# First-layer attention scores: two 64-row products on two key copies in place of two 128-row products on four

## What was changed

KM has two copies. Copy 0 holds heads 0 and 2 and zeros elsewhere, copy 1 heads 1 and 3; the factors for this are sums of columns of the head mask, made by GpSimd. ACT writes copy 0 and DVE copy 1. A score product now takes only 64 of the partitions, 0 to 63 for heads 0 and 1 and 64 to 127 for heads 2 and 3, and writes the same bank and columns as before. Both score products are issued first, then both mask products.

```diff
--- before.py
+++ after.py
@@ -410,7 +410,8 @@
 
             XR = sbi("XR", [P, T0, D])
             XN = sbi("XN", [P, T0, D])
-            KM = sbi("KM", [P, NH0, PADC])
+            KM = sbi("KM", [P, 2, PADC])
+            alternate = sbi("alternate", [P, 2])
             QT = sbi("QT", [P, PADC])
             V = sbi("V", [P, T0 + 1, D])
             masks = sbi("masks", [P, 3, 2, KW], BF16)
@@ -460,6 +461,7 @@
                     pool.memset(zeros[:, :], 0.0).then_inc(pool_init, 1)
 
                     pool.wait_ge(loaded_a, 48)
+                    pool.tensor_tensor(alternate[:, :], w("headmask")[:, 0:2], w("headmask")[:, 2:4], ALU.add).then_inc(cast, 1)
                     pool.tensor_copy(idb[:, :], ident).then_inc(cast, 1)
                     pool.tensor_copy(ones_b[:, :], w("ones3")).then_inc(cast, 1)
                     for n in range(2):
@@ -469,8 +471,8 @@
                         pool.wait_ge(cast, casts.add(ins))
 
                     casts = Count(cast)
-                    casts.n = 4
-                    pool.wait_ge(cast, 4)
+                    casts.n = 5
+                    pool.wait_ge(cast, 5)
 
                     b1 = w("b1row")
                     pool.wait_ge(pool_init, 4)
@@ -515,14 +517,13 @@
                         normalise(k)
                         if k + 2 < len(GROUPS):
                             statistics(k + 2)
-                    dve.wait_ge(loaded_a, 48)
+                    dve.wait_ge(cast, 1)
                     for j in range(5):
                         dve.wait_ge(qk_ready, 2 * j + 2)
                         n = NB if j < 4 else PADC - 4 * NB
-                        dve.wait_ge(k_out, 2 * (j + 1))
-                        for h in (2, 3):
-                            dve.tensor_scalar(KM[:, h, NB * j:NB * j + n], ps[:, 4 + j % 2, 0:n],
-                                              w("headmask")[:, h:h + 1], None, ALU.mult).then_inc(k_out_dve, 1)
+                        dve.wait_ge(k_out, j + 1)
+                        dve.tensor_scalar(KM[:, 1, NB * j:NB * j + n], ps[:, 4 + j % 2, 0:n],
+                                          alternate[:, 1:2], None, ALU.mult).then_inc(k_out_dve, 1)
                     for j in (1, 3):
                         dve.wait_ge(v_ready, j + 1)
                         dve.tensor_copy(V[:, 4 * j:4 * j + 4, :], ps[:, 6 + j % 2, :].rearrange("p (t d) -> p t d", d=P)).then_inc(v_out_dve, 1)
@@ -548,9 +549,10 @@
                         act.wait_ge(qk_ready, 2 * j + 1)
                         act.activation(QT[:, NB * j:NB * j + n], ps[:, 2 + j % 2, 0:n], ACT.Copy).then_inc(q_out, 1)
                         act.wait_ge(qk_ready, 2 * j + 2)
-                        for h in (0, 1):
-                            act.activation(KM[:, h, NB * j:NB * j + n], ps[:, 4 + j % 2, 0:n], ACT.Copy,
-                                           scale=w("headmask")[:, h:h + 1]).then_inc(k_out, 1)
+                        if j == 0:
+                            act.wait_ge(cast, 1)
+                        act.activation(KM[:, 0, NB * j:NB * j + n], ps[:, 4 + j % 2, 0:n], ACT.Copy,
+                                       scale=alternate[:, 0:1]).then_inc(k_out, 1)
 
                     deviations(0)
                     deviations(1)
@@ -588,8 +590,8 @@
                         pe.wait_ge(xt_ready, j + 1)
                         if j >= 2:
                             pe.wait_ge(q_out, j - 1)
-                            pe.wait_ge(k_out, 2 * (j - 1))
-                            pe.wait_ge(k_out_dve, 2 * (j - 1))
+                            pe.wait_ge(k_out, j - 1)
+                            pe.wait_ge(k_out_dve, j - 1)
                         pe.matmul(ps[:, 2 + j % 2, 0:n], w("wqT"), XT[:, NB * j:NB * j + n], start=True, stop=True).then_inc(qk_ready, 1)
                         pe.matmul(ps[:, 4 + j % 2, 0:n], w("wkT"), XT[:, NB * j:NB * j + n], start=True, stop=True).then_inc(qk_ready, 1)
 
@@ -628,7 +630,7 @@
             with nc.Block() as block:
                 @block.tensor
                 def _(pe):
-                    pe.wait_ge(cast, 4)
+                    pe.wait_ge(cast, 5)
                     for s in range(T0 + 2):
                         t, g, l = s, s - 1, s - 2
                         if t < T0:
@@ -637,10 +639,11 @@
                                 pe.wait_ge(q["pta_out"], t)
                                 pe.wait_ge(q["ptb_out"], t)
                             for k in range(2):
-                                dst = ps[:, SB[k], 0:2 * KW]
-                                pe.matmul(dst, QT[:, NPM + P * t:NPM + P * (t + 1)],
-                                          KM[:, 2 * k:2 * k + 2, P * t:P * t + KW], start=True, stop=False)
-                                ins = pe.matmul(dst, idb[:, :], masks[:, m, :, :], start=False, stop=True)
+                                rows = slice(P // 2 * k, P // 2 * (k + 1))
+                                pe.matmul(ps[:, SB[k], 0:2 * KW], QT[rows, NPM + P * t:NPM + P * (t + 1)],
+                                          KM[rows, :, P * t:P * t + KW], start=True, stop=False)
+                            for k in range(2):
+                                ins = pe.matmul(ps[:, SB[k], 0:2 * KW], idb[:, :], masks[:, m, :, :], start=False, stop=True)
                             ins.then_inc(q["s_ready"], 1)
                         if 0 <= g < T0:
                             if g:
```

## What the kernel has to compute

```python
q = (x_in @ wq.T).reshape(B, S, h, dh).transpose(0, 2, 1, 3)      # h = 4, dh = 32
k = (x_in @ wk.T).reshape(B, S, h, dh).transpose(0, 2, 1, 3)
v = (x_in @ wv.T).reshape(B, S, h, dh).transpose(0, 2, 1, 3)
mask = (j <= i) & (j > i - WINDOW)
logits = jnp.einsum('bhqd,bhkd->bhqk', q, k) / np.sqrt(dh)
logits = jnp.where(mask, logits, NEG)
attn = jax.nn.softmax(logits, axis=-1)
out = jnp.einsum('bhqk,bhkd->bhqd', attn, v)
```

## Baseline

| what | before |
|---|---|
| median of the runs | 940.39 us |
| the profiled execution: its own time / its span | 942.2 us / 940.1 us |
| mean granted clock of PE | 0.905 |
| PE busy, 60 to 100 us (inside the loop) | 39.68 of 40 us |
| DVE, ACT, POOL busy there | 24.62, 17.61, 8.47 us |
| granted clock there / at 40 to 50 us | 1.00 / 0.73 |
| L641, score products: busy, records, mean | 29.1 us, 68, 511 ns |
| L643, mask products: busy, records, mean | 11.5 us, 34, 338 ns |
| L552, key copies by ACT, 512 columns: mean | 684 ns |
| L524, key copies by DVE, 512 columns: mean | 747 ns |
| L687, first products with V, on four column groups: mean of a record | 293 ns |
| L753, row maxima by DVE: mean of one of two | 553 ns |
| half-clock step: first L641 starts 46.24 us, next step's | 58.12 us |
| same step: second L641 starts 48.00 us, its mask product | 49.28 us |

### Its profile

One profiled execution on the slowest core, in us unless ns is written; L12 is line 12 of the kernel. 1 busy time (PEld: TensorE's weight loads), 2 busy tenths in 40 slices (PEclk: granted clock), 3 DMA queues, 4 the chain that ended last, 5 costly groups with the idle time before them and its releaser, 6 DMA issues. The chain is left out here.

```text
span 940.1 us, 15903 instructions
## 1 busy us (share of the span) xinstructions
PE 765.7 (81%) x5742; PEld 365.4 (39%) x5759; DVE 595.1 (63%) x1206; ACT 517.7 (55%) x1137; POOL 170.6 (18%) x261
## 2 busy tenths in 40 slices
PE   2799999979844899987270599999999999999644
PEld 1456565644322677764130023232323232332421
DVE  4556566552456233466750979898989898992286
ACT  1634344424532444462230078888888788889564
POOL 3011222220017601407231000000001110000010
PEclk9999999999955899999585589999999999999958
DMA  9600000000021331202223100111010101000001
GB/s 314 182 1 1 1 1 1 1 1 1 0 84 46 124 93 41 65 27 78 86 83 104 49 30 8 47 41 61 27 74 24 76 25 63 2 2 2 1 0 45
DMA packets 32028, 44.99 MB, mean 48 GB/s; under 512 B 3488, under 2 KB 26656, under 8 KB 30032
## 3 DMA queue, kind: packets, MB, share of 16 engines
q1 hardware_dynamic: 29248, 37.75, 11.6%
q0 software_dynamic: 2560, 4.41, 1.7%
q10 hardware_dynamic: 144, 1.81, 0.5%
HBM read 31.43 MB, written 12.32 MB: 47 GB/s over the span
## 5 line engine op out<-in xcount | busy, mean ns | idle before, releaser
L1833 DVE TENSOR_REDUCE sa_NM<-ps 128x1 f32<-128x1024 f32 x256 | 301.0, 1217 | 62.2 <-PE ps L1716 60.0
L1796 ACT ACTIVATE sa_PR<-ps 128x512 f32<-128x512 f32 x512 | 270.2, 599 | 50.0 <-PE ps L1734 48.2
L1734 PE MATMUL ps<-sa_QS,sa_KS 75*32 75x512 bf16 x2048 | 158.8, 386 | 10.2 <-DMA sa_QS<-sa_MT 7.8
L1745 PE MATMUL ps<-sa_PR,sa_VG 128*32 128x512 f32 x1024 | 133.3, 596 | 0.3 <-ACT sa_PR L1796 0.2
L1715 PE MATMUL ps<-sa_KS,sa_QS 64*128 64x512 bf16 x256 | 94.3, 407 | 41.0 <-PEq L1414 27.7
L1716 PE MATMUL ps<-sa_KH,sa_QH 64*128 64x512 bf16 x256 | 94.3, 407 | 0.0
L1734 PEld LDWEIGHTS ps<-sa_QS,sa_KS 75*32 75x32 bf16 x2048 | 43.8, 94 | 111.9 <-ACT sa_PR L1796 61.5
L1715 PEld LDWEIGHTS ps<-sa_KS,sa_QS 64*128 64x128 bf16 x256 | 22.1, 93 | 135.9 <-issue 80.6
L1302 DVE TENSOR_TENSOR ex_h<-ex_sg,ps 128x352 f32<-128x352 f32 x46 | 23.8, 518 | 67.2 <-ACT ex_sg L1170 59.7
L342 PE MATMUL ps<-WA,ATT 128*128 128x128 f32 x48 | 15.6, 453 | 52.9 <-ACT ATT L298 31.5
L1667 POOL CAST sa_MP<-sa_NM 128x16 bf16<-128x16 f32 x16 | 3.1, 195 | 236.7 <-DVE sa_NM L1833 236.7
(11 more groups left out here) (289 smaller groups left out, 1291.6 us busy)
## 6 DMA issues: line engine op xcount, KB each, us to landing
sa_QS<-parts_q SPq DMA_DIRECT2D x24, 192.0 KB
sa_KS<-parts_k SPq DMA_DIRECT2D x24, 192.0 KB
sa_QH<-parts_q SPq DMA_DIRECT2D x16, 192.0 KB
sorted_x<-zeros SPq DMA_DIRECT2D x2, 1472.0 KB, 11.5
sorted_y<-ex_ys SPq DMA_DIRECT2D x46, 64.0 KB
WE<-pack_b SPq DMA_DIRECT2D x2, 1408.0 KB, 8.2
WC<-pack_c SPq DMA_DIRECT2D x1, 1924.5 KB, 7.3
WA<-pack_a ACTq DMA_DIRECT2D x1, 1766.0 KB, 7.1
```

Source lines behind the costliest of these rows:

```text
L1734: ins = pe.matmul(ps[32 * c:32 * (c + 1), bank(n), :], KS[0:KR, g % NQ, kc // 4, h, k:k + 32], QS[0:KR, g % NQ, u % 2, h, :], start=True, ...
L1745: ins = pe.matmul(ps[32 * h:32 * (h + 1), PV, :], VG[:, (u // 2) % 2, kc, h, :], PR[:, kc % 2, h, :], start=(kc == 0), stop=(kc == KC - 1) ...
L1796: act.activation(PR[:, kc % 2, h, :], ps[:, bank(n), :], ACT.Exp, scale=SCALE).then_inc(ring_used, 1)
L1833: dve.tensor_reduce(NM[:, v % 2, x:x + 1], ps[:, 2 * (t % 2):2 * (t % 2) + 2, :].rearrange("p b n -> p (b n)"), AX.X, ALU.max, negate=True ...
```

## On the chip

Run time went down by 0.66%.

| what | before | after |
|---|---|---|
| median of 17 runs each | 943.42 us | 936.94 us |
| ratio, 95% interval | | 0.9934, 0.9914 to 0.9953 |
| the profiled execution's span | 940.1 us | 935.0 us |
| first score product of the loop starts | 38.61 us | 37.68 us |
| a settled step of the loop | 9.24 us | 8.90 us |

The kernel is 0.7% faster: 6.5 us by the medians, 4.4 to 8.1 us by the interval. The direction is as forecast, the size about half of the 12 us.

A forecast was written before the change was run, and what follows sets the result against it. The prediction took PE to bound the first layer's loop; 8.6 us (fifteen steps), 0.64 us (step 0) and about 1.3 us (step 1) make 10.5 us, plus 1.5 us ahead of the loop: 12 us, so 928.4 us, range 925.5 to 935.5.

The forecast's parts named there:

- What bounds the loop: First layer's 17-step loop: PE is the bound, with hardly a gap; DVE, ACT and POOL wait or run in its shadow.
- That both halves run at once in f32: Loop's score products: row halves overlap, pair in 0.64 us instead of 1.28 us; if not, only 1.5 us is left.
- the two passes of one product would block the queue: Loop's score pair: only the middle two of four records overlap, half of the loop's gain, about 934 us.
- That the pair costs 0.64 us, and the MLP product behind it (L649 before, L652 after) starts 0.57 us earlier: Settled loop step: pair 0.64 us instead of 1.28 us, L649 starting at 105.37 us instead of 105.94 us.
- That dz caps the gain: Settled loop step: L649 needs the bank dz reads until 105.22 us, so it starts only 0.57 us earlier.
- 15 settled steps: First layer's loop: fifteen steps, each 0.57 us shorter, give 8.6 us.
- step 0: First step of the loop: gives 0.64 us.
- step 1, at half clock: Second step of the loop, where a score product took 1.28 us: gives about 1.3 us.
- ahead of the loop: Before the loop: key copies fall from four to two a chunk, PE waits less, ACT freed by 0.68 us; 1.5 us.
- at the end of the loop: Whole gain by the loop's end: 10.5 us in the loop plus 1.5 us ahead of it, 12 us.
- The way to a slower kernel: In the loop, idler PE loses full clock for some five steps, each 2.6 us longer: 952 us; slower 0.03.

The follow-up runs named there:

- the other four kernels: The kernel before with order alone changed (ratio 1.0002); 64 rows, old order (1.0143); 64-row pair in new order, four key copies (0.9936); that pair on one row half (1.0079).

## Afterwards

### Why the prediction had the right direction and about double the gain

**Main cause.** The change saved 0.64 us a step by running the two score products side by side, and gave back 0.30 us a step, the toll of one visit: PE goes from products over all 128 rows to products over 64 rows, and back. A settled step of the loop went from 9.24 to 8.90 us. With the same 64-row products in the old order, which never overlap and make two such visits a step, the step took 9.84 us and the kernel 956.57 us; with both products on the same row half, one visit and no overlap, 9.54 us and 949.83 us; with only the order of the 128-row products changed, 9.24 us and no difference (ratio 1.0002). So one visit without overlap costs 0.30 us and two cost 0.60 us; the overlap is worth 9.54 - 8.90 = 0.64 us, its full size, and the visit costs the same with it. Over the 17 steps this made the loop end 7.5 us earlier, and the kernel 6.5 us faster by the medians in place of the 12 us forecast.

**What bounds the loop: right.** The prediction took PE as the bound and counted a shorter PE as a shorter step. From the last MLP product ahead of the scores to the first one behind the masks it was 2.57 us before and 2.24 us after, and the whole step moved by the same third of a microsecond, from 9.24 to 8.90 us.

**That both halves run at once in f32: right.** The prediction argued this from two bf16 products on different row halves and from f32 products on four column groups. Both first passes start at 100.32 us, both second ones at 100.74 us. Its fear that the two passes of one product would block the queue, and leave half of the overlap, did not come true, although half of the gain is what came out: the same number from another cause. The Trainium skill, "TensorE: Matmul & The Clock Gate", part 3, says that products in different row groups run concurrently; the trace agrees, with starts that the profile shows at the same 100.32 us.

**That the pair costs 0.64 us, and the MLP product behind it (L649 before, L652 after) starts 0.57 us earlier: wrong.** This is the step that failed. It priced the products and left out the way in and out: the term for the pair was 0.64 us, and the pair with its toll measured 0.95 us. Read by starts, three pieces of about 0.10 us make up the toll. One lies ahead of the pair (1.06 us instead of 0.96 us from the MLP product to the scores). The other two lie between the pair's start and the mask product (0.85 instead of 0.64 us): with both products on one row half, where the passes can be read one by one, the first pass took 0.42 us and the last 0.41 us, and those between 0.33 and 0.32 us. The piece in the first pass is likely a weight load that is not hidden, as the load begins with its product instead of 0.43 us ahead; no run tested that, nor what PE does in the other two. The Trainium skill, "TensorEngine Tiling (Array Packing)", section "Key Properties", says that changing the tiling mode drains TensorE, while changing the tile alone does not. By that rule the settled steps without a visit, with one and with two (no overlap in any of them) come out in the order measured, 9.24, 9.54 and 9.84 us, and the trace agrees, with 0.30 us for each visit.

**A sign was in the trace of before.** The first products with V (L687), on four column groups of 32, start late too. Timeline of the kernel before:

```profile
101.78 0.39 PE L676 MATMUL ps<-nwoT,OT 128*128 128x128 f32 x2
102.00 0.39 PE L681 MATMUL ps<-WA,rwide 128*128 128x128 f32 x2
102.31 0.43 PE L687 MATMUL ps<-PTA,V 128*32 128x128 f32 x8
```

L676 and L681 have the same shape, and the second starts 0.22 us after the first. L687, on 32 columns, starts 0.31 us after L681: 0.09 us more, where no wait is named. The prediction read from L687 that eight records overlap, and not when they began. That this is the same toll was not tested, and not every change of shape shows one. Around the products on 64 columns (L668) of the same step there is next to none:

```profile
99.93 0.64 PE L666 MATMUL ps<-WA,Pm 128*128 128x128 f32 x4
100.40 0.60 PE L668 MATMUL ps<-WA,Pm 128*64 128x128 f32 x4
100.84 1.10 PE L675 MATMUL ps<-WA,hT 128*128 128x128 f32 x8
```

Four such records take 0.44 us by L676 and L681 (0.22 us for two); here it is 0.47 us from L666 to L668 and 0.44 us from L668 to L675. No run shows whether PE treats those as another tiling.

**That dz caps the gain: not reached.** The MLP product behind the masks overwrites the bank that dz, a gradient computed by DVE, reads; the prediction let it start no earlier than dz allows, and took 0.07 us a step off the 0.64 us for that. In the kernel after dz ends at 101.11 us (100.42 + 0.69) and the weight load of that product starts at 101.34 us, when the mask product has begun. The cap could have mattered only without the toll.

**The terms of the sum.** Starts in the two traces give them:

| term | forecast | measured |
|---|---|---|
| 15 settled steps | 8.6 us | 5.1 us (15 x 0.34) |
| step 0 | 0.64 us | 0.50 us |
| step 1, at half clock | 1.3 us | 0.90 us |
| ahead of the loop | 1.5 us | 0.93 us |
| at the end of the loop | 12.0 us | 7.5 us (207.88 - 200.42) |
| from there to the last stage | 0 | -2.4 us (690.67 and 693.02 us long) |

The loop's own miss is 4.0 us of 10.5 us: 3.5 us of it in the settled steps, where the toll of 0.30 us stands against the 0.07 us taken off for dz. In step 1 the clock differed as well (granted clock of 45 to 55 us 0.68 before and 0.76 after), so its 0.90 us is not the change's alone. The forecast was also counted down from 940.39 us, the median of three runs; 17 runs gave 943.42 us, so that 3 us of the distance between 928.4 and 936.94 us are the starting point's.

Ahead of the loop 1.5 us were forecast and 0.93 us measured. From its second group of four transposes on, PE needed 18.42 us to the loop's start before and 17.21 us after, 1.2 us less; with the four key copies kept it was 18.30 to 19.03 us in the other four kernels. But that group started 0.28 us later, at 20.47 instead of 20.19 us. It started at 20.02 to 20.45 us in the four others, which share all code up to there with the kernel before, so this piece need not be the change's.

**What was given back behind the loop: not settled.** The code there is the same. In the two profiled executions one piece of the difference is plain: the first products of the updated MLP took 5.40 us before and 6.66 us after, and the granted clock over them was 0.67 before and 0.54 after. PE has nothing to do in the 2 us ahead of them; its clock stayed at 1.00 there before, and fell within them after (0.80 on the mean). In the kernel with only the order changed they took 5.40 us again, and in the three others with 64-row products 6.35 to 6.75 us. Why the clock fell earlier in these was not found. Timelines of before and of after:

```profile
211.61 5.40 PE L910 MATMUL ps<-XT,um_w1n 128*128 128x512 f32 x8 [1.99 <-DVE um_w2n L861]
```

```profile
204.16 6.66 PE L913 MATMUL ps<-XT,um_w1n 128*128 128x512 f32 x8 [1.99 <-DVE um_w2n L864]
```

The piece from the loop's end to the last stage took 690.7 and 691.2 us in the two kernels whose scores use 128 rows, and 692.2 to 693.2 us in the four with 64 rows. That is one execution each, while the 17 runs of one kernel alone spread over 7 us (after) and 10 us (before). The loop's gain of 7.5 us lies within the interval of the whole, 4.4 to 8.1 us, so the times do not need such a loss.

**The way to a slower kernel: did not happen.** The prediction feared that PE, idle more often, would lose its full clock in the loop. From 60 to 100 us the granted clock is 1.00 before and after, and PE was busy for 39.68 and 39.71 of the 40 us.

### What to carry to other kernels

Small products side by side on row halves are worth their full overlap, but each visit to them between full-array products costs a toll, here 0.30 us at full clock; with 0.64 us to overlap, half of the gain goes. Put the products on row halves next to each other and count the visits, not the products; and split a product by rows for overlap only, since without it the same edit made the kernel 1.4% slower. When pricing such a change, read starts and the starts of weight loads at a place where the shape already changes: the busy time of the score products, which fell by 12.8 us here, shows none of the toll.

### What the runs showed of the hardware

- A lone 64-row f32 product of 384 columns held PE longer than the 128-row one it replaced: 0.85 us instead of 0.64 us to the next product's start. Two in a row on the same half took 1.48 us, 0.64 us each and 0.20 us once for both. Halving the rows saves no time by itself.
- Two f32 products on different row halves start each of their two passes together, though they were issued one after the other.
- The first stretch at half clock in the loop was of different length in kernels that differ little: the granted clock of 45 to 55 us was 0.68 before, 0.50 with 64 rows in the old order, and 1.00 with only the order changed. Its cause was not looked for.
